# A decoder layer with gated experts on one core: weight copies moved to GpSimd, multipliers broadcast from SBUF, a bf16 product ahead of each set of scores

**Profiler page.** The page is one execution under the profiler, slowest core; times in us unless marked ns, Lnnn a source line. Parts: engine busy times, 40 slices in busy tenths (PEclk is TensorE's granted clock), DMA queues, the critical chain, the costliest instruction groups (busy, mean ns, idle before and its releaser), DMA issues.

```text
span 150.3 us, 2697 instructions
## 1 busy us (share of the span) xinstructions
PE 134.5 (89%) x913; PEld 99.1 (66%) x913; DVE 100.2 (67%) x271; ACT 90.4 (60%) x174; POOL 60.9 (41%) x88
## 2 busy tenths in 40 slices
PE   7999799989999999854999996999999999999640
PEld 2677587845657888423788875877868888888320
DVE  1259879897667667403897886666575666766763
ACT  3377859891335389506957497656546666766820
POOL 7008971004008404013556336543334566555300
PEclk9999999985558999998799999999999999999997
DMA  4959960000004995999423321404431454430022
GB/s 115 310 136 311 390 261 4 0 4 0 2 4 48 204 211 111 173 169 320 136 96 122 127 80 47 110 7 153 132 102 38 146 130 121 127 110 0 2 70 70
DMA packets 10730, 17.67 MB, mean 118 GB/s; under 512 B 1711, under 2 KB 4799, under 8 KB 10717
## 3 DMA queue, kind: packets, MB, share of 16 engines
q1 hardware_dynamic: 9564, 13.64, 29.2%
q0 software_dynamic: 864, 3.34, 12.1%
q10 hardware_dynamic: 288, 0.52, 1.1%
HBM read 16.92 MB, written 0.59 MB: 116 GB/s over the span
## 4 chain that ended last, share of the span: by engine, by line
POOL 25%; issue 20%; PE 19%; DMA 17%; DVE 8%; SPq 5%; ACT 3%; POOLq 1%; DVEq 0%; ACTq 0%
POOL ek L816 19%; DMA pT<-comb_d 9%; DMA bo_bc<-boX_d 4%; DMA comb_d<-combT 4%; PE bank L509 3%; PE bank L483 3%; PE bank L486 2%; POOL xb L730 2%; DVE mA L922 2%; POOL stacks L735 2%; SPq L292 1%; PE bank L588 1%; DVE stacks L913 1%; PE bank L432 1%; PE bank L578 1%
## 5 line engine op out<-in xcount | busy, mean ns | idle before, releaser
L816 POOL TENSOR_TENSOR ek<-ek,pT 128x512 f32<-128x512 f32 x30 | 38.5, 1288 | 41.6 <-ACT ek L1136 32.5
L1041 DVE SCALAR_TENSOR_TENSOR bank<-bank,b_sb,ek 128x512 f32<-128x512 f32 x34 | 25.7, 757 | 28.0 <-POOL ek L816 27.6
L1136 ACT ACTIVATE ek<-bank,b_sb 128x512 f32<-128x512 f32 x34 | 23.3, 687 | 18.2 <-PE bank L580 18.2
L578 PE MATMUL bank<-x2hi,w1hi 128*128 128x512 f32 x68 | 28.1, 414 | 5.6 <-DVE alo L1046 5.6
L1136 ACT ACTIVATE stacks<-bank,mult_sb 128x512 fp32r<-128x512 f32 x34 | 23.3, 686 | 11.1 <-DVE bank L1041 9.4
L580 PE MATMUL bank<-x2hi,w1lo 128*128 128x512 f32 x68 | 27.3, 402 | 0.0
L579 PE MATMUL bank<-x2lo,w1hi 128*128 128x512 f32 x68 | 27.1, 399 | 0.0
L1046 DVE SCALAR_TENSOR_TENSOR alo<-bank,mult_sb,stacks 128x512 fp32r<-128x512 f32 x34 | 25.3, 743 | 0.7 <-ACT stacks L1136 0.6
L578 PEld LDWEIGHTS bank<-x2hi,w1hi 128*128 128x128 f32 x68 | 13.0, 191 | 10.5 <-DVE alo L1046 8.1
L588 PE MATMUL bank<-stacks,w2hi 128*128 128x512 f32 x34 | 14.2, 419 | 1.2 <-DVE alo L1046 1.1
L580 PEld LDWEIGHTS bank<-x2hi,w1lo 128*128 128x128 f32 x68 | 13.0, 191 | 3.0
(11 more groups left out here) (193 smaller groups left out, 230.6 us busy)
## 6 DMA issues: line engine op xcount, KB each, us to landing
pT<-comb_d SPq DMA_DIRECT2D x30, 256.0 KB, 3.3
pT<-w1T_d SPq DMA_DIRECT2D x3, 512.0 KB, 6.1
w1lo<-w1T_d POOLq DMA_DIRECT2D x3, 512.0 KB, 6.6
pT<-w1T_d SPq DMA_DIRECT2D x1, 640.0 KB, 8.1
w1lo<-w1T_d POOLq DMA_DIRECT2D x1, 640.0 KB, 7.2
early<-w2T_d SPq DMA_DIRECT2D x1, 576.0 KB, 7.3
w2lo<-w2T_d POOLq DMA_DIRECT2D x1, 576.0 KB, 11.2
early<-xT_d ACTq DMA_DIRECT2D x2, 256.0 KB, 4.0
```

The source lines that it names most:

```text
L578: mm(bk[:], w1hi[:, u, c], x2hi[:, s, :], start=True, stop=False)
L816: pool.tensor_tensor(gl[:, n % 2, :], gl[:, n % 2, :], comb_bc[:, s, e % UPL, :], ALU.mult).then_inc(S["gc_ready"], 1)
L1041: dve.scalar_tensor_tensor(out=hb, in0=hb, scalar=b1_sb[:, u, 0:1], in1=gl[:, n % 2, :], op0=add_, op1=mul_).then_inc(S["a_ready"], 1)
L1136: return nc.scalar.activation(out, in_, f, **kw)
```

**Starting point.**

- time, median of 3 runs: 151.8 us (151.03 to 152.01)
- time of the profiled execution, its span: 152.09 us, 150.3 us
- busy PE / VectorE / ScalarE / GpSimd: 134.5 / 100.2 / 90.4 / 60.9 us
- share of GpSimd's line 816 in the chain that ended last: 19%
- granted TensorE clock, mean: 0.938

**Computes.**

```python
x = _layernorm(x + _L0_attn_ref(x, Wq, Wk, Wv, Wo, bo))                  # x: 2 x 512 x 128
x = _layernorm(x + _L0_xattn_ref(x, ctx, ctx, ..., 1))                   # 16 heads of 8, softmax over 154
x = _layernorm(x + _L0_ffn_ref(x, gate_w, fc1_w, ...))
...
logits = xt @ gate_w.T                                                   # in _L0_ffn_ref
scores = jax.nn.softmax(logits, axis=-1)
topk_w, topk_idx = jax.lax.top_k(scores, TOPK)
topk_w = topk_w / (jnp.sum(topk_w, axis=-1, keepdims=True) + 1e-20)
comb = jnp.zeros((T, E), xt.dtype).at[jnp.arange(T)[:, None], topk_idx].add(topk_w)
h = jnp.einsum('td,efd->etf', xt, fc1_w) + fc1_b[:, None, :]
xh, g = (h[..., :F], h[..., F:])
a = jax.nn.gelu(g, approximate=False) * xh * geglu_mult[:, None, :]
yexp = jnp.einsum('etf,edf->etd', a, fc2_w) + fc2_b[:, None, :]
y = jnp.einsum('etd,te->td', yexp, comb)
```

**Change tried.** Four of the six negated weight copies go from VectorE to GpSimd, each followed by its accumulating load; the last two stay on VectorE and come right after the last split of the maxima. ScalarE rounds the last group of w2 before the probabilities, not after them. The store of combT to device memory is gone: the broadcasts read one row of combT in SBUF. One bf16 product of 256 columns into the bank about to be overwritten stands ahead of each of the 16 sets of scores.

```diff
+FILL = 2
...
-            sp.wait_ge(S["cT_ready"], 1)
-            sp.dma_start(comb_dram[:, 0, :], combT[0:E, 0, :]).then_inc(S["comb_stored0"], 16)
             sp.wait_ge(S["pv_mm"], 2)
             for s in range(B):
-                if s:
-                    sp.wait_ge(S["cT_ready"], 2)
-                    sp.dma_start(comb_dram[:, 1, :], combT[0:E, 1, :]).then_inc(S["comb_stored1"], 16)
-                sp.wait_ge(S[f"comb_stored{s}"], 16)
+                sp.wait_ge(S["cT_ready"], s + 1)
                 for e in range(E):
                     j = e % UPL
                     if e >= UPL:
                         sp.wait_ge(S["gc_ready"], s * E + e - UPL + 1)
-                    sp.dma_start(comb_bc[:, s, j, :], comb_dram[e, s, :].partition_broadcast(P)).then_inc(slot_filled[s][j], 16)
+                    sp.dma_start(comb_bc[:, s, j, :], combT[e:e + 1, s, :].unsqueeze(1).broadcast_to([1, P, N])).then_inc(slot_filled[s][j], 16)
...
+            def keep_busy(to):
+
+                mm(to[:, 0:FILL * P].rearrange("p (a n) -> p a n", a=FILL), ident16[:], ident16[:].unsqueeze(1).broadcast_to([P, FILL, P]),
+                   start=True, stop=True)
...
+                keep_busy(bank[SPAIR[b][p][0]])
...
+                keep_busy(bank[TPAIR[p][0]])
...
+            def w1_neg(k):
+                u0, u1 = W1G[k]
+                pool.wait_ge(S["w1hi_ready"], k + 1)
+                pool.tensor_scalar(w1lo[:, u0:u1, :], w1hi[:, u0:u1, :].bitcast(F32), -1.0, None, ALU.mult).then_inc(S["w1neg_ready"], 1)
...
             attended_bias(0)
-            for t in (0, 1, 4, 5):
-                masked_sum(t)
+            w1_neg(0)
             w1lo_add(0)
-            attended_bias(1)
+            w1_neg(1)
             w1lo_add(1)
+            masked_sum(0)
+            masked_sum(1)
+            w1_neg(2)
+            w1lo_add(2)
+            masked_sum(4)
+            masked_sum(5)
+            w2_neg(0)
             w2lo_add(0)
-            w1lo_add(2)
             w1lo_add(3)
             w2lo_add(1)
+            attended_bias(1)
...
+            def late_neg():
+
+                u0, u1 = W1G[3]
+                dve.wait_ge(S["w1hi_ready"], 4)
+                dve.tensor_scalar(w1lo[:, u0:u1, :], w1hi[:, u0:u1, :].bitcast(F32), -1.0, None, mul_).then_inc(S["neg_late"], 1)
+                u0, u1 = W2G[1]
+                dve.wait_ge(S["w2hi_ready"], 2)
+                dve.tensor_scalar(w2lo[:, u0:u1, :], w2hi[:, u0:u1, :].bitcast(F32), -1.0, None, mul_).then_inc(S["neg_late"], 1)
...
             maxima_split(1)
+            late_neg()
             masked_norm()
             maxima_add(1)
             second_apply((0, 1, 4, 5), 1)
-            w1_neg(0)
-            w1_neg(1)
-            w2_neg(0)
             x2_split(0)
-            w1_neg(2)
...
             attended(0)
-            w2_neg(1)
             o_normalise(1)
             second_apply((2, 3), 2)
-            w1_neg(3)
...
             first_rsqrt(3)
+            w2_high(1)
             probabilities(0, 0)
...
             probabilities_B(1)
-            w2_high(1)
             comb_copy(0)
```

More of the change, by code:

```diff
@@ L185, in build @@
                  "lnv2_done rstd2_ready x2_ready x2T_mm x2hi_ready x2lo_ready g_hi g_lo lg_mm lg_ready top_ready vals_ready rep_ready "
-                 "dl_ready el_ready gate_sums comb_ready cT_mm cT_ready comb_stored0 comb_stored1 "
-                 "w1hi_ready w2hi_ready w1neg_ready w2neg_ready w1lo0 w1lo1 w1lo2 w1lo3 w2lo0 w2lo1 "
+                 "dl_ready el_ready gate_sums comb_ready cT_mm cT_ready "
+                 "w1hi_ready w2hi_ready w1neg_ready w2neg_ready neg_late w1lo0 w1lo1 w1lo2 w1lo3 w2lo0 w2lo1 "
                  "g_mm h_mm gelu_done gc_ready a_ready ahi_ready alo_ready fc2_mm yT0_ready yT1_ready "
@@ L747, in va_copies, with w2_neg @@
                                    ALU.mult).then_inc(S["va_ready"], 1)
+            def w1_neg(k):
+                u0, u1 = W1G[k]
+                pool.wait_ge(S["w1hi_ready"], k + 1)
+                pool.tensor_scalar(w1lo[:, u0:u1, :], w1hi[:, u0:u1, :].bitcast(F32), -1.0, None, ALU.mult).then_inc(S["w1neg_ready"], 1)
+            def w2_neg(k):
+                u0, u1 = W2G[k]
+                pool.wait_ge(S["w2hi_ready"], k + 1)
+                pool.tensor_scalar(w2lo[:, u0:u1, :], w2hi[:, u0:u1, :].bitcast(F32), -1.0, None, ALU.mult).then_inc(S["w2neg_ready"], 1)
             def w1lo_add(k):
                 u0, u1 = W1G[k]
-                pool.wait_ge(S["w1neg_ready"], k + 1)
+                if k == 3:
+                    pool.wait_ge(S["neg_late"], 1)
+                else:
+                    pool.wait_ge(S["w1neg_ready"], k + 1)
                 pool.dma_start(w1lo[:, u0:u1, :], w1T[:, u0:u1, :], accum_op=ALU.add).then_inc(S[f"w1lo{k}"], 16)
@@ L755, in w2lo_add @@
                 u0, u1 = W2G[k]
-                pool.wait_ge(S["w2neg_ready"], k + 1)
+                if k == 1:
+                    pool.wait_ge(S["neg_late"], 2)
+                else:
+                    pool.wait_ge(S["w2neg_ready"], k + 1)
                 pool.dma_start(w2lo[:, u0:u1, :], w2T[:, u0:u1, :], accum_op=ALU.add).then_inc(S[f"w2lo{k}"], 16)
```

**After the run.** The kernel now needs 121.5% more time.

The changed kernel takes 333.65 us (332.34 to 335.5), against 151.91 us for the kernel before on the same chip: a ratio of 2.215, 95% interval 2.191 to 2.240. The profiled execution has a span of 330.6 us. Some executions of every kernel here run in a slower state, a few per cent longer; ratios compare the others only, with the kernel before measured anew beside each run, so a ratio can differ a little from the quotient of two medians.

What follows compares the result with a forecast made beforehand. TensorE was taken to bound the kernel from about 34 to 46 us, and the expert loop but for its wait for the first multipliers. 151.8 - 6.9 + 0.1 gave about 145 us, range 139.5 to 149.5.

Steps and rivals of the forecast that it cites:

- a broadcast needs 3.3 us in the median: Start of the expert loop: multipliers asked for at 55.3 us would be there before the first gated expert at 61 us.
- strongest way to slower: Broadcasts reading one partition 128 times, unpriced: at 10.2 us each, thirty need 306 us, kernel about 360; slower had chance 0.21.
- second estimate: Broadcasts from partitions 0 to 3 through one port at 27.6 GB/s: an estimated 9.5 us each, kernel about 340 us.
- The 6.9 us for the wait at the first gated expert: Expert loop, TensorE: dropping the store and moving late weight loads ahead returns 3.7 idle, 1.7 low-clock and 1.5 us smaller waits.
- the copies on GpSimd fill idle time: Weight copies on GpSimd use idle time; two of them, 1.5 us, stand before VectorE's normalisation, and only part shows.
- the extra products hold the clock half the time and come out near zero: Attention stretch: sixteen products cost 0.16 us each, 2.6 us; holding the clock returns at most 4.9 us, half counted.

**Why the prediction was wrong.**

The prediction was 145 us, with 139.5 to 149.5; measured were 333.65 us, 2.2 times the kernel before.

**The main cause.** Each broadcast reads one row of combT, that is one SBUF partition, 128 times over. Reads out of one partition came at 27 GB/s, so 256 KB took 9.8 us, against the 2.1 us at which gated products followed each other in the steady part of the loop before. The gated experts came every 8.53 us on average instead of 2.49; over 29 steps that is 175 of the 180 us. The kernel before with only these broadcasts changed took 330.42 us, and the changed kernel with memory broadcasts put back 151.98 us: the broadcasts out of SBUF are both enough for the slowdown and needed for it.

**What is short is a way out of SBUF that neighbouring partitions share.** With broadcasts of the same bytes read from partitions 0, 4, 8 and 12, at about the same DMA share as from partitions 0 to 3 (0.26 and 0.23), the kernel took 156.41 us in place of 396.95 us, and moved 97 GB/s in place of 25; from sixteen partitions it was 97 GB/s as well. The changed kernel itself points to groups of four: in its second half three gaps of 9.8 us and one of 4 to 5 us alternate, the short one ahead of rows 3, 7, 11 and 14, which fits with a next row that belongs to another group and can be read beside the last one. The page "SBUF — State Buffer" of the Trainium skill, section "Door 1: The DMA port swizzle", gives the groups (partitions 0 to 3 on one port, 4 to 7 on another) and measures 27.6 GB/s for one port and 104 for partitions 0 to 15. The traces agree, at 27 and 97 GB/s, though at 97 GB/s GpSimd waited only 11.9 us in all for its broadcasts, so that figure is not shown to be a limit.

**The step that failed** was that a broadcast needs 3.3 us in the median, so that multipliers asked for at 55.3 us are there before the first gated expert. The 3.3 us are the price of broadcasts out of device memory, and were carried over to another source that no row had priced. Out of one SBUF row a broadcast landed 9.8 us behind the one before it, and 28.2 us in the median after its issue. The prediction did name this as its strongest way to slower, at about 360 us if every broadcast took as long as the slowest on record (10.2 us), and gave "slower" a chance of 0.21. So the mechanism was named, and the weight was put on the wrong side: a source that no row prices was taken to cost what another source costs. The prediction's second estimate for it, 340 us by the 27.6 GB/s of the Trainium skill's section named above, missed the measured time by 2%.

**The 6.9 us for the wait at the first gated expert** (3.7 us of idle time, 1.7 us of low clock behind it and 1.5 us of smaller waits) were right about the wait and wrong about the time. With the broadcasts from memory and all else as changed, the store took 1.54 us in place of 4.57, the first broadcast 3.13 in place of 9.80, and TensorE no longer idled from 66 to 70 us; the kernel took 1.0028 (0.9976 to 1.008) of the time before. The low clock from 70 to 74 us came back as forecast, from 0.57 to 1.00. But TensorE's idle time between 60 and 94 us fell only from 5.6 to 3.8 us, with 1.23 us of it now at a wait behind ScalarE's two table loads of 1.28 us, which had cost TensorE no idle time before; and the first matmul of the loop came 2.5 us later (58.06 against 55.58 us). A wait that is taken away uncovers others.

**That the copies on GpSimd fill idle time** was wrong. GpSimd had the time, but VectorE did not have it to give: copies of 16 and 4 elements, 0.18 and 0.16 us before, stood until GpSimd's copy of 3.06 us ended, 3.60 us in all, ahead of the later set of maxima, for which TensorE's transposed scores wait. With that one copy moved to VectorE the 3.60 became 0.57 us. What the hold costs the kernel is only in part shown. With memory broadcasts and without the extra products, TensorE stood 1.08 us for the late maxima, the clock was 0.52 from 46 to 53 us where it had been 0.98, and the loop started at 59.43 us, 3.9 us later than before. With the products it started 2.5 us later, and the products took TensorE's time in place of the wait. With the one copy moved back, the ratio went from 1.0028 to 0.9932, with intervals that overlap, and the loop started no earlier. The page "SBUF — State Buffer" of the Trainium skill, section "Who interferes with whom", says that some VectorE operations and GpSimd take one pair of ports by turns, the later one waiting in full. The trace agrees to 0.1 us: with memory broadcasts put back, three VectorE operations that were held up ended at 33.40, 38.29 and 43.09 us, and GpSimd's copies at 33.36, 38.21 and 43.06 us. Which engine came first is less clear: in the last of the three VectorE's copy is shown to begin 0.5 us ahead of GpSimd's.

**That the extra products hold the clock half the time and come out near zero** was about right in the sum and not in its price. The sixteen took 0.20 to 0.35 us each, 4.1 us in all, where 0.16 and 2.6 us had been put down; part of that fell where TensorE would have waited. They kept the clock up longer at either end (0.94 against 0.73 from 30 to 35 us, 0.86 against 0.52 from 46 to 53 us), and not in between (0.50 from 35 to 46 us in both); with and without them the ratios were 1.0028 and 0.9999, no difference that the ratios show.

**What to carry to other kernels.**

Price a DMA by where it reads as well as by where it writes: one row of SBUF broadcast to all partitions ran at 27 GB/s here, with nearly all DMA engines at it (share 0.90), and a source spread over rows 0, 4, 8 and 12 ran 3.6 times as fast with a quarter of them. A high DMA share with few GB/s is the sign to look for: 0.90 stood beside 27 GB/s and beside 97 GB/s. Before giving idle time of GpSimd to copies, look at what VectorE does in the same microseconds, and before booking the whole of a wait as a gain, look at what runs underneath it.

**What the runs showed of the hardware that was not expected.**

- The share of the DMA engines says little of their work. Four engines' worth (0.26) moved 97 GB/s from four rows that lie apart; nearly all sixteen (0.90) moved 97 GB/s from sixteen rows and 27 GB/s from one.
- A broadcast out of one 2 KB row of device memory does not have this limit: 256 KB landed 3.0 us after issue at best and 3.2 us in the median in the run with the memory broadcasts put back. The 1.5 us in the row for tile comb_d of the kernel before is one of its two stores of 30 KB, not a broadcast; there, too, the broadcasts took 3.0 us at best.
- GpSimd needs 2.8 to 3.1 us to negate 128 x 1024 float32 values; VectorE's same operation took 0.69 us. While GpSimd's ran, a VectorE copy of 16 elements a partition took 3.60 us.
